# Scatters of 128 lanes instead of 125 in the edge walk of a four-layer graph network

## What was changed

Every scatter of the walk takes all 128 partitions of `pos_ring` and `rec_ring`, and not the first 125. Partitions 125 to 127 of `rec_ring` hold zeros throughout. Ahead of the walk one VectorE instruction fills `pos_ring` with positions in a part of the first lane that no one reads; the walk's own positions overwrite partitions 0 to 124 only, so the other three keep theirs. Each of the 16 slots of `pos_ring` and each partition has a row of its own there. A second small instruction makes the offset column `dump_f`.

```diff
-    assert NT_D + 2 * ST <= LANE and NTB <= LANE
+    SPARE = LANE - P * (4 * ST + 1)
+    assert NT_D <= SPARE and NTB <= SPARE
...
+        dump_f = sb("dump_f", [P, 1])
...
                             pool.indirect_dma_start(
-                                rec, bass.IndirectOffsetOnAxis(ap=pos_ring[0:EP, h, j, k:k + 1], axis=0),
-                                rec_ring[0:EP, h, j, words], None).then_inc(scattered[h], 16)
+                                rec, bass.IndirectOffsetOnAxis(ap=pos_ring[:, h, j, k:k + 1], axis=0),
+                                rec_ring[:, h, j, words], None).then_inc(scattered[h], 16)
...
+            V.tensor_scalar(dump_f[:], pid_f[:], float(SPARE), None, ALU.add)
...
+            V.tensor_scalar(pos_ring[:].rearrange("p h j k -> p (h j k)"), col_f[:, 0:4 * ST], float(P), dump_f[:], ALU.mult, ALU.add)
             V.tensor_scalar(lower, col_f[0:EP, 0:EP], pid_f[0:EP], None, ALU.is_lt)
             v.drain().then_inc(tables_ready, 1)
```

## The program it belongs to

```python
def _segment_sum(src, seg, n):
    return jax.ops.segment_sum(src, seg, n)
...
    edge_index = jnp.stack([src, dst])
    h = jnp.maximum(_layernorm(x, axis=-1), 0.0)
    x = x + _L0_gnn_ref(h, src, dst, L0_gnn_W, L0_gnn_b)
    h = jnp.maximum(_layernorm(x, axis=-1), 0.0)
    x = x + _L1_gnn_ref(h, edge_index, edge_weight, L1_gnn_W_self, L1_gnn_W_neigh, L1_gnn_bias)
    h = jnp.maximum(_layernorm(x, axis=-1), 0.0)
    x = x + _L2_gnn_ref(h, L2_gnn_r, L2_gnn_gamma, L2_gnn_beta, L2_gnn_kernels, edge_index, edge_type_1000)
    h = jnp.maximum(_layernorm(x, axis=-1), 0.0)
    x = x + _L3_gnn_ref(h, edge_index, edge_attr_16, L3_gnn_Ws, L3_gnn_Wes, L3_gnn_a_srcs, L3_gnn_a_dsts, L3_gnn_a_edges, L3_gnn_biases, L3_gnn_mid_ws)
    return x
```

## The kernel as it stood

| what | value |
| --- | --- |
| time, median of 3 runs | 11874.83 us (11856.76 to 11875.83) |
| time of the profiled execution, and its span | 11874.76 us, 11872.6 us |
| TensorE busy | 9003.4 us (76%) |
| VectorE busy | 5066.0 us (43%) |
| ScalarE busy | 1103.0 us (9%) |
| GpSimd busy | 7562.1 us (64%) |
| share of GpSimd in the chain that ended last | 45% |
| of it, scatters of the walk (L748) into `rec_b`, into `rec_dst` | 7%, 7% |
| start of the first and of the last scatter of the walk | 391.5 us, 2896.6 us |
| granted clock of TensorE from 600 to 2000 us | 0.50 |

### Profiler output for the unedited kernel

How to read it: one execution, slowest core, us unless ns; L and a number is a source line. 1 busy time by engine, 2 the same in 40 slices (tenths; PEclk the granted TensorE clock), 3 DMA queues, 4 the chain that set the end, 5 groups by cost and what they waited for, 6 DMA issues and landing times.

```text
span 11872.6 us, 231631 instructions
## 1 busy us (share of the span) xinstructions
PE 9003.4 (76%) x69500; PEld 8245.0 (69%) x69512; DVE 5066.0 (43%) x16205; ACT 1103.0 (9%) x4214; POOL 7562.1 (64%) x7201
## 2 busy tenths in 40 slices
PE   6666666664788889886879767977797779767976
PEld 5555555543788778886879667966696669666966
DVE  8655555555444435313172227222732273227322
ACT  0000000000133560000000000000000000000000
POOL 0588888887677667400067766775677667765776
PEclk6555555555899999998855555555555555555555
DMA  1233333332233441454661126111611161116111
GB/s 62 57 63 65 64 64 64 64 65 53 81 113 130 160 165 60 144 217 172 219 221 54 53 63 222 54 53 41 233 52 52 43 231 52 52 45 229 53 53 54
DMA packets 516694, 1184.93 MB, mean 100 GB/s; under 512 B 162552, under 2 KB 290723, under 8 KB 498578
## 3 DMA queue, kind: packets, MB, share of 16 engines
q1 hardware_dynamic: 281062, 797.91, 21.1%
q0 software_dynamic: 230240, 372.03, 12.2%
q10 hardware_dynamic: 5056, 10.16, 0.2%
HBM read 1026.39 MB, written 151.41 MB: 99 GB/s over the span
## 4 chain that ended last, share of the span: by engine, by line
POOL 45%; PE 22%; issue 18%; DMA 7%; DVE 6%; DVEq 2%; ACT 1%; POOLq 0%; ACTq 0%; SPq 0%
POOL AGG L773 7%; POOL rec_b L748 7%; POOL rec_dst L748 7%; POOL row_ring L773 6%; PE ps L983 6%; POOL X L773 5%; POOL REC L773 4%; POOL H L773 4%; PE ps L934 4%; PE ps L962 3%; DMA TB<-lo_d 2%; DMA TA<-lo_d 2%; PE ps L960 2%; POOL col_f L773 2%; DMA rec_dst<-rec_ring,pos_ring 2%
## 5 line engine op out<-in xcount | busy, mean ns | idle before, releaser
L932 PEld LDWEIGHTS ps<-ones_f,dw_ring 128*128 128x128 f32 x8320 | 2253.0, 331 | 944.5 <-issue 944.4
L1348 DVE TENSOR_SCALAR dw_ring<-col_f,t_lo,t_alpha 128x128 f32<-128x128 f32 x4160 | 1139.8, 366 | 3283.5 <-PE ps L934 3280.2
L932 PE MATMUL ps<-ones_f,dw_ring 128*128 128x1 f32 x8320 | 1813.5, 287 | 853.8 <-DMA X<-table,idx_ring 171.0
L773 POOL DMA_INDIRECT row_ring<-table,idx_ring x528 | 518.1, 981 | 1480.2 <-DMA table<-TA 1162.9
L748 POOL DMA_INDIRECT rec_b<-rec_ring,pos_ring x800 | 1008.7, 1261 | 566.5 <-DVE pos_ring L1276 323.0
L853 PE MATMUL ps<-row_ring,dw_ring 125*128 125x150 f32 x1600 | 682.7, 529 | 880.0 <-ACT bkt_seen L630 867.5
L748 POOL DMA_INDIRECT rec_dst<-rec_ring,pos_ring x800 | 1010.2, 1263 | 243.9 <-issue 236.6
L853 PEld LDWEIGHTS ps<-row_ring,dw_ring 125*128 125x128 f32 x1600 | 430.5, 330 | 904.1 <-ACT bkt_seen L630 891.5
L773 POOL DMA_INDIRECT H<-table,idx_ring x768 | 753.0, 981 | 467.9 <-issue 231.7
L773 POOL DMA_INDIRECT AGG<-table,idx_ring x792 | 783.7, 990 | 241.4 <-issue 241.4
L773 POOL DMA_INDIRECT X<-table,idx_ring x792 | 781.5, 987 | 241.4 <-issue 241.4
(11 more groups left out here) (432 smaller groups left out, 18860.4 us busy)
## 6 DMA issues: line engine op xcount, KB each, us to landing
REC<-adj SPq DMA_DIRECT2D x125, 1600.0 KB, 6.2
TB<-lo_d SPq DMA_DIRECT2D x265, 512.0 KB
TA<-lo_d SPq DMA_DIRECT2D x260, 512.0 KB
adj<-REC SPq DMA_DIRECT2D x125, 960.0 KB
TA<-rows_f SPq DMA_DIRECT2D x200, 500.0 KB, 5.0
TA<-rows_h SPq DMA_DIRECT2D x200, 250.0 KB, 5.4
rec_b<-rec_ring,pos_ring POOLq DMA_INDIRECT x800, 3.0
rec_dst<-rec_ring,pos_ring POOLq DMA_INDIRECT x800, 2.8
```

What stands on the lines that cost most here:

```text
L773: pool.indirect_dma_start(rows_in[place][:, j, :], None, tab, bass.IndirectOffsetOnAxis(ap=idx_ring[:, place, j:j + 1], axis=0)).then_inc( ...
L932: nc.tensor.matmul(psf[:, bass.ds(blocks[j] + W_SUM, 1)], dw_ring[:, u % 2, j, :], ones_f[:, 0:1], start=False, stop=False, skip_group_che ...
L1348: last = V.tensor_scalar(dw_ring[:, u % 2, j, :], col_f[:, 0:P], t_lo[:, tl], t_alpha[:, tl], ALU.is_equal, ALU.mult)
```

## Timing with the edit

The kernel now needs 2.2% less time.

| | before | after |
| --- | --- | --- |
| time, median | 11875.33 us (11856.76 to 11888.95) | 11607.49 us (11593.06 to 11620.89) |
| span of the profiled execution | 11872.6 us | 11608.5 us |
| first to last scatter of the walk | 391.45 to 2896.62 us: 2505.2 us | 392.40 to 2627.55 us: 2235.2 us |
| GpSimd busy with these scatters | 2018.9 us | 1693.9 us |
| GpSimd idle between them | 487.4 us | 542.2 us |

The ratio of the times is 0.9776, 95% interval 0.9763 to 0.9789: 268 us less. The walk alone became 270 us shorter; what follows it took 8976 us before and 8981 us after. So the whole change of time lies in the walk.

What follows compares the result with a forecast made beforehand. The prediction took GpSimd's issue of 1600 scatters to bound the walk; 0.22 us off each gives 352 us, and 11874.8 - 352 = 11523 us. It predicted 11525 us, range 11440 to 11680, with faster at 0.9.

Steps and rivals of the forecast that it cites:

- Where the bound lies: In the walk, GpSimd issuing 1600 scatters is the bound; its idle time is nearly all "issue", 0.30 us ahead of each.
- the chains of TensorE and VectorE: Per group in the walk, both chains need about 8 us and stay hidden behind GpSimd's 10.1 us after the change.
- Its own 11.9 and 10.1 us for a group: GpSimd's time per group of eight scatters in the walk: 8 x 1.48 us before, 8 x 1.26 us after.
- The price of a scatter of 128 lanes: Walk scatters would cost 0.96 us, as clean self-loop scatters do, 0.22 us less than with 125 lanes.
- Its rival: Walk scatters take 1.46 us throughout beside a working VectorE: 448 us more, 12323 us; chance of slower 0.05.
- The number of lanes seems to decide it: For GpSimd's scatters, the lane count sets the price, and 128 lanes are cheaper than 125, 0.96 against 1.18 us.
- The sum, 0.22 us off each of 1600 scatters, 352 us: Gain over all the walk's scatters, reaching the kernel's end in full: 11874.8 - 352 = 11523 us.

## Review

### Why the prediction was right, and 84 us too high in the gain

**The main cause.** The walk is bound by what GpSimd spends on issuing 1600 scatters, and a clean scatter takes it 1.18 us with 125 lanes and 0.96 us with 128. That made the walk 270 us shorter (2505.2 to 2235.2 us), and the kernel went from 11875.33 to 11607.49 us. With only the 800 scatters into one table at 128 lanes, GpSimd was busy for 139 us less, against 325 us with both, and each scatter had the price of its own count (0.97 and 1.19 us). In the five kernels without stops (lanes into the two tables: 125 and 125, 112 and 120, 64 and 127, 124 and 126, 122 and 117) GpSimd was busy with the scatters for 1691 to 2949 us, and its idle time between them was 487 us in every one: the walk grew and shrank with GpSimd's busy time, one for one.

**Where the bound lies: right.** The prediction read it from idle time that is nearly all "issue", 0.30 us ahead of each scatter. After the change GpSimd still waits for no other compute engine once the walk has started: what is put down to ScalarE is 33.8 us in 111 pieces of 0.30 us, the usual step. A group takes 11.2 us on average (2235.2 / 200), above the 8 us or so that the prediction gave the chains of TensorE and VectorE. Its own 11.9 and 10.1 us for a group before and after count clean scatters alone; the groups took 12.5 and 11.2 us.

**The price of a scatter of 128 lanes: right.** It was taken from the 25 self-loop scatters behind the walk, which write the same table with 128 lanes and took 0.96 us where nothing disturbed them. The median after is 0.959 us. Its rival, in which scatters beside a busy VectorE take the 1.46 us of some self-loop scatters all through the walk, did not come.

**"The number of lanes seems to decide it", and 128 is the cheaper one: right for 125 and 128, but not the rule.** The forecast held because its price came from a DMA of the very same count. What decides is not how many lanes but how the count divides. Medians of one scatter on GpSimd, from the kernel before, the changed kernel and those with other counts:

| lanes | as equal parts, at most 16 | lanes in one part | us |
| --- | --- | --- | --- |
| 64 | 16 x 4 | 4 | 0.904 |
| 112 | 16 x 7 | 7 | 0.944 |
| 128 | 16 x 8 | 8 | 0.959 |
| 120 | 15 x 8 | 8 | 0.992 |
| 126 | 14 x 9 | 9 | 0.974 |
| 117 | 13 x 9 | 9 | 0.974 |
| 125 | 5 x 25 | 25 | 1.18 |
| 124 | 4 x 31 | 31 | 1.326 |
| 122 | 2 x 61 | 61 | 1.666 |
| 127 | 1 x 127 | 127 | 2.548 |

From 4 to 127 lanes in a part the time rises by 0.0134 us for each ((2.548 - 0.904) / 123), and this line meets the other counts within 0.06 us. The rule was formed on six of the counts (64, 112, 120, 125, 127 and 128) and then foretold 117, 122 and 126 within its ranges and 124 to 0.03 us. That multiples of 16 or the full 128 partitions are what counts is ruled out by the quick 120 lanes, and multiples of 8 by the quick 117 and 126. The trace of the kernel before already held a hint: the last self-loop scatter moves the 53 nodes left over, a prime, and took 1.57 us, where the line gives 0.904 + 49 x 0.0134 = 1.56 us; VectorE had ended its work 1.1 us before it began. In the timeline of the kernel before it is this row:

```profile
2940.03 1.57 POOL L754 DMA_INDIRECT rec_dst<-REC,loop_pos  x1 [0.31 <-issue]
```

The Trainium skill, "DMA: Bandwidth & Descriptors", section "Why a DMA increments its semaphore by 16 and not by 1", states that a DMA is spread over the largest number of engines up to 16 that divides the outer dimension of both its access patterns, and names 127 partitions as a case that puts everything on one. The same section has an exception for some direct copies issued by GpSimd. The durations of these indirect scatters agree with the rule (127 lanes 2.55 us, 128 lanes 0.96 us). The runs show durations on GpSimd, not how many engines took part.

**The sum, 0.22 us off each of 1600 scatters, 352 us: the term that was mis-sized.** 268 us came, 270 us of it in the walk of the profiled execution. Two things took the rest, and both can be read off the walk.

First, 55 us went into stops that the prediction did not have. It asked only whether TensorE, ScalarE or VectorE would hold the walk, and not whether GpSimd would begin to wait for its own transfers. Once in 112 scatters of 128 lanes it stopped for 1.6 to 7.3 us; the long stops ended 1.8 us after the scatters of the group before had landed. With 112 lanes into one table and 120 into the other, GpSimd was busy just as long (1691.5 us against 1693.9 us) but never stopped, and the walk was 57 us shorter. So the price of the stops is shown; what sets them off is not. They came 14 times with 128 lanes, 21 times with 128 and 125 in turn, and never with 125 alone, 112 and 120, 124 and 126, 122 and 117, or 64 and 127; no rule was found that gives all of these. The trace before holds three short stops that look alike: among the 128-lane gathers behind the walk, three times and 96 gathers apart, GpSimd was idle for 1.53 us for "issue" instead of 0.30, as in this row. Whether they have the same cause is not shown.

```profile
4043.13 0.94 POOL L773 DMA_INDIRECT AGG<-table_r,idx_ring  x1 [1.53 <-issue]
```

Second, busy time fell by 325 us and not by 352: the mean fell from 1.262 to 1.058 us, less than the median. The delays over a clean scatter grew from 0.08 to 0.10 us on average, from 129 to 159 us in all. They fall where VectorE works: of the scatters that overlap no VectorE instruction (343 in the changed kernel, 476 before) the longest took 0.97 and 1.19 us. The long delays, above 0.5 us, became fewer (91 before, 67 after; 95 and 67 us); it is the short ones that grew, from 34 to 93 us. Each of the 65 scatters of the changed kernel that took between 1.55 and 2.45 us overlaps the same run of VectorE instructions, and they are just the scatters that had all of L1252 inside their span. One of them, from the timeline of the changed kernel:

```profile
924.78 2.03 POOL L750 DMA_INDIRECT rec_dst<-rec_ring,pos_ring  x1 [0.31 <-issue]
925.02 0.35 DVE L1251 TENSOR_TENSOR row_ring<-block_b,TB 125x200 f32<-125x200 bf16 x1
925.30 0.67 DVE L1252 TENSOR_TENSOR dw_ring<-col_f,TB 125x512 f32<-125x512 f32 x1
926.05 0.49 DVE L1254 TENSOR_REDUCE REC<-TB 125x20 f32<-125x320 f32 x1
926.61 0.68 DVE L1256 TENSOR_TENSOR row_ring<-row_ring,REC 125x500 f32<-125x500 f32 x1
927.12 1.00 POOL L750 DMA_INDIRECT rec_b<-rec_ring,pos_ring  x1 [0.30 <-issue]
```

The scatter takes 2.03 us instead of 0.96 beside these, and the next one 1.00. The same run of instructions stands in each of the 200 groups, and 135 of these runs met no such scatter, so it matters how the two fall together. That the instructions cause it is argued from the overlap; no run took them away. The account closes: 325 us less busy time, less 55 us more idle time, is the 270 us by which the walk became shorter.

### What to carry to other kernels

Where GpSimd's issue of indirect DMAs is the bound, choose the number of rows of each by its divisors: padding 125 to 128 with rows that write to a spare place made a scatter 0.22 us cheaper, and 127 would have made it 1.37 us dearer. Take the price from a DMA of the same count in the same trace, from an undisturbed one, and then ask what the faster issue will wait for next, the engine's own earlier transfers included: here stops that ended with their landing took 55 us of the gain.

### What was unexpected of the hardware

A scatter of more rows can be far cheaper than one of fewer: 128 lanes 0.96 us, 127 lanes 2.55 us, 64 lanes 0.90 us. Where a count divides into few parts, the transfers take more of the DMA engines' time too. In the DMA view from 600 to 2600 us the queue of GpSimd's transfers (packets, MB, share of 16 engines) read, for the kernel before, the changed one, and the one with 64 and 127 lanes:

```profile
q0 software_dynamic: 40937, 5.33, 7.1%
```

```profile
q0 software_dynamic: 45856, 4.49, 2.3%
```

```profile
q0 software_dynamic: 37218, 5.98, 26.2%
```

With 128 lanes more scatters in the same 2000 us (1433 instead of 1280) took a third of the engines' time that they took with 125; with 64 and 127 lanes, 932 scatters took nearly four times as much. That time did not bound the walk: with 125 lanes, and with 64 and 127, GpSimd never stopped, and the stops came with 128 lanes, the smallest share of the three.
